# One node pair per turn: fold, own product and projection of a pair brought into a single turn of the convolution loop

## The chip, the cores and the metric

The kernel runs on one core of one Trainium2 chip. Its time is the device time of one execution in microseconds (us), all in float32. Each engine (PE for matrix products, DVE and ACT for elementwise work, POOL, which issues the indirect gathers, and SP, which issues all other transfers) runs its own instruction stream; they meet only at semaphores.

## The reference

The reference is a layer of a graph network in two halves over 12500 nodes and 212500 edges that are sorted by destination. The change lies in the first half, which is cut here to what it computes:

```python
h = silu(edge_scalars @ fc_w1 / sqrt(8)) * 1.679          # 64 per edge
w = h @ fc_w2 / sqrt(64)                                  # 4 x 64 per edge
xg = y[edge_src]                                          # y = x @ lin1, gathered
mids = products of w, xg and edge_attr                    # 8 x 64 per edge
agg = segment_sum(mids, edge_dst)                         # per node
x1 = layernorm(x + sin(pi/8) * self(x) + cos(pi/8) * lin2(agg) / sqrt(20))
```

The second half (graph attention on x1, with a softmax per destination, a layer norm and the residual) starts when the first has stored x1 and its projection `xp = x1 @ lin_w`.

## The kernel before

The first half is the function `convolve_in_order`. Edges are taken in groups of 12 tiles of 128 edges (139 groups); a group is four subs of three tiles, and the edges of a sub fall on at most 32 neighbouring nodes. Three groups (b = 0, 1, 2) make a turn i, and there are 47 turns, the last with one group. A group has six units u = 0 to 5 of two tiles each. In a unit DVE multiplies (`products`, L1340 and L1345) and writes the selection matrices of the next group (`select`, L1325); PE adds the products up over nodes (`add_up`, L1020), hands a sub's sums on to the next sub (`hand_on`, L1037), makes the weights of two units later (`weigh`, L1000), and in units 0 and 1 the hidden layer of the next group (`hidden`, L987). ACT takes the silu (L1181) and copies each finished sub out of PSUM (`copy_out`, L1191). POOL gathers the rows of y, one tile at a time, eight to ten tiles ahead of PE (L970).

SP issues everything else, in one fixed order per group: the loads of a group (`load`, L856 and L861), then the four subs of three groups earlier (`store`, L875 and L877). Since neighbouring subs overlap in the table `sub_sum_rows`, each store waits until the one before it has landed (L872). All of these waits are made by one helper at L112.

Beside the edges runs the work per node. 256 nodes are a pair; there are 49 pairs, 45 of them in the loop and four in a tail after it. For one pair there are, in this order:

1. `load_sums` (SP, L894), which reads the pair's rows of `sub_sum_rows` when every sub of the turns before is stored; `load_x` (SP, L884 and L886) brings x.
2. `fold` (DVE, L1358 and L1359), then `turn_sums` (PE, L1050) twice, each with a copy by `take_sums` (ACT, L1198).
3. `add_self` (PE, L1060 and L1063) and `add_x` (DVE, L1371 and L1373), which raises `pre_done`; `moments` (DVE, L1383) and `root` (ACT, L1204).
4. `normalise` (DVE, L1399), `turn_normed` (PE, L1072), `project` (PE, L1080) twice, with `take_normed` and `take_projected` (ACT, L1211, L1219).
5. `store_pair` (SP, L900, L902, L904).

All PE results of the pairs go through the one PSUM bank of the hidden layer, between the silu of one group and the hidden layer of the next. The units in which these steps stand are written out by hand. Before the change pair i-1 is folded in turn i in group 1, unit 1, its own product is in group 2, unit 2 and `add_x` in group 2, unit 4, and its normalising and projection stand in group 0 of the turn after. The turns 0, 1 and 2 are written out (peeled), 3 to 45 are one hardware loop, and the last is written out again. In the last turn SP calls `load_x` for the four tail pairs ahead of the stores of that turn, and the fourth of them waits at L883 for `pre_done` of pair 44.

Of the kernel before, what the change touches and what calls it, by code (L numbers as in the profile page):

```python
# [49 lines left out]
SUB_TURN = 3  # L50
# [693 lines left out]
def in_subs(eng, body, peeled=3):  # L744

    in_turns(eng, SUB_GROUPS, SUB_TURN, body, peeled)


def convolve_in_order(nc, io, c, y, sums, x1, xpa, att, kept):
# [10 lines left out]
    with Phase(nc, "sub", kept) as ph:  # L760
# [69 lines left out]
        def sums_pair(i):  # L830

            return type(i) is not int or 0 < i <= LOOP_PAIRS

        def normed_pair(i):

            return type(i) is not int or 1 < i <= LOOP_PAIRS + 1
# [9 lines left out]
        with nc.Block(no_gpsimd_drain=True) as block:  # L846
            @block.sync
            def _(sp):
# [72 lines left out]
                def turn(i):  # L921
                    for b in range(SUB_TURN):
# [3 lines left out]
                        if is_pair(i, 0) and b == 0:  # L926
                            weights()
                        if b == 0 and is_pair(i, SUB_TURNS - 1):
# [50 lines left out]
            def _(pe):  # L979
# [104 lines left out]
                def bank_of_hidden(i, b, u, g):  # L1084

                    if normed_pair(i) and b == 0:
                        if u == 2:
                            if has(i, b, 1):
                                pe.wait_ge(silu_done, 2 * g + 4)
                            else:  # L1090
                                pe.wait_ge(pre_done, LOOP_PAIRS)
                            turn_normed(i - 2, 0, psum_h)
                        if u == 3:
                            project(i - 2, 0, psum_h)
                        if u == 4:
                            pe.wait_ge(p_copied, 2 * i - 3)
                            project(i - 2, 1, psum_h)
                    if sums_pair(i) and b == 1:
                        if u == 2:
                            pe.wait_ge(silu_done, 2 * g + 4)  # L1100
                            turn_sums(i - 1, 0, 0, psum_h)
                        if u == 3:
                            pe.wait_ge(turned_copied, 2 * i - 1)
                            turn_sums(i - 1, 1, 0, psum_h)
                    if sums_pair(i) and (b, u) == (2, 2):
                        pe.wait_ge(silu_done, 2 * g + 4)
                        add_self(i - 1, 0, i, psum_h)

                def free_hidden(i, b):

                    if b == 0 and normed_pair(i):
# [2042 lines left out]
```

## Time and profile before

| what | value |
|---|---|
| median of 3 runs | 4607.02 us (4605.85 to 4610.6) |
| the profiled execution, its own time | 4605.85 us |
| its span, first to last instruction | 4604.4 us |
| first half | to about 2453 us, where the attention's first loads are issued |
| PE busy | 4208.1 us (91%) |
| DVE busy | 3601.3 us (78%) |
| POOL busy | 3215.5 us (70%) |
| ACT busy | 1560.0 us (34%) |
| DMA | 649.86 MB, 141 GB/s |

The time runs about 1.45 us past the span, since it also holds what lies around the first and the last instruction. A busy PE in the table is a PE with an instruction under way, not one at its peak. DMA issues of SP are not counted as busy, so SP has no line in the first part of the page; what SP does is read from the timeline of its queue and from its waits. In the page's slices the first half shows PE at nine tenths of busy time almost throughout and a PE clock of nine tenths of full or more.

### The profile page before, as it was taken

Reading aid. Unit: us, or ns where it says so; the run is one execution under the profiler, and the core shown is the slowest. Engines: PE = TensorE matmul, PEld = TensorE weight load, DVE = VectorE, ACT = ScalarE, POOL = GpSimd, SP = SyncE. Lnnn points to the kernel's source line nnn. Section 1 sums busy time; section 2 is a strip of 40 time slices with the busy share of each in tenths; the row PEclk is TensorE's granted clock in tenths of the full one; section 3 lists DMA queues with packets and bytes.
Section 4 is the critical chain, followed back from the end, with each engine's and each line's share of the span. In section 5 each row is a group of like instructions: output and inputs, shape, how many; then the busy total and the mean of one; then the engine's idle time right before and its main releaser. Section 6 shows DMA issues by size and latency. Waiting matters only on the chain. (4 is left out here: it accounts for less than half of the span.)

```text
span 4604.4 us, 116318 instructions
## 1 busy us (share of the span) xinstructions
PE 4208.1 (91%) x33992; PEld 2707.7 (59%) x33992; DVE 3601.3 (78%) x10598; ACT 1560.0 (34%) x3203; POOL 3215.5 (70%) x3385
## 2 busy tenths in 40 slices
PE   6999999999999999999966999899999898999988
PEld 5555554555555555555544677676766666766666
DVE  2777777777777777777754888888888888888887
ACT  4222222222222222222212444444444444444444
POOL 3767676667667767676735777777777777777774
PEclk8999999999999999999987878888888888888887
DMA  7555555555555555555543444444444444444443
GB/s 266 155 152 164 156 151 158 154 150 160 155 150 163 157 150 161 153 154 158 156 129 102 124 125 123 125 123 125 123 124 124 124 124 124 124 124 124 124 124 84
DMA packets 410282, 649.86 MB, mean 141 GB/s; under 512 B 138008, under 2 KB 270442, under 8 KB 410204
## 3 DMA queue, kind: packets, MB, share of 16 engines
q0 software_dynamic: 161120, 444.76, 35.2%
q1 hardware_dynamic: 249084, 204.19, 14.3%
q8 instruction: 32, 0.52, 0.0%
q14 instruction: 46, 0.38, 0.0%
HBM read 546.95 MB, written 101.68 MB: 141 GB/s over the span
## 5 line engine op out<-in xcount | busy, mean ns | idle before, releaser
L970 POOL DMA_INDIRECT sub_xg<-y_rows,sub_meta x1668 | 1599.5, 959 | 683.8 <-issue 476.5
L2335 POOL DMA_INDIRECT ord_xg<-xpa_rows,ord_meta x1666 | 1594.8, 957 | 510.9 <-issue 466.0
L2403 PE MATMUL ord_a<-ord_xg,ord_sel 128*128 128x264 f32 x3332 | 1145.4, 479 | 112.7 <-DVE ord_xg L2766 112.3
L1020 PE MATMUL sub_a<-sub_mids,sub_sel 128*32 128x128 f32 (+1 forms) x13344 | 1013.2, 309 | 116.6 <-DVE sub_mids L1345 116.5
L2403 PEld LDWEIGHTS ord_a<-ord_xg,ord_sel 128*128 128x128 f32 x3332 | 723.6, 238 | 253.2 <-DVE ord_xg L2766 126.4
L1345 DVE TENSOR_TENSOR sub_mids<-sub_w,sub_xg 128x384 f32<-128x384 f32 x1668 | 843.0, 546 | 0.0
L1020 PEld LDWEIGHTS sub_a<-sub_mids,sub_sel 128*32 128x32 f32 x13344 | 443.0, 110 | 519.8 <-issue 268.1
L1340 DVE TENSOR_TENSOR sub_mids<-sub_w,sub_xg 128x256 f32<-128x256 f32 x834 | 350.8, 421 | 374.1 <-PE sub_w L1000 346.4
L1000 PE MATMUL sub_w<-sub_fc,sub_ht 64*128 64x256 f32 x3336 | 592.0, 432 | 0.0
L1037 PE MATMUL sub_a<-sub_agg_s,sub_hand_col 128*32 128x128 f32 (+1 forms) x4440 | 515.7, 304 | 0.0
L2766 DVE TENSOR_TENSOR ord_xg<-ord_xg,ord_prob 128x1024 f32<-128x1024 f32 x476 | 510.2, 1072 | 0.0
L1325 DVE SCALAR_TENSOR_TENSOR sub_sel<-sub_dve,sub_rel,sub_meta 128x128 f32<-128x128 f32 x1668 | 499.2, 340 | 0.2 <-issue 0.2
L1191 ACT ACTIVATE sub_agg_s<-sub_a 128x256 f32<-128x256 f32 x556 | 212.8, 383 | 823.9 <-PE sub_a L1037 803.9
L1000 PEld LDWEIGHTS sub_w<-sub_fc,sub_ht 64*128 64x128 f32 x3336 | 254.1, 186 | 350.5 <-issue 338.9
L2362 PEld LDWEIGHTS ord_i<-ord_ai,ord_sel_t 128*128 128x128 f32 x3332 | 438.3, 211 | 7.8
L2362 PE MATMUL ord_i<-ord_ai,ord_sel_t 128*128 128x8 f32 x3332 | 427.3, 268 | 0.0
L2469 ACT ACTIVATE ord_sel_t<-ord_s 128x512 f32<-128x512 f32 x476 | 257.1, 540 | 470.9 <-PE ord_s L2351 470.9
L2351 PE MATMUL ord_s<-ident,ord_sel 128*128 128x128 f32 x1666 | 281.0, 287 | 58.1 <-ACT ord_sel_t L2469 57.6
L2351 PEld LDWEIGHTS ord_s<-ident,ord_sel 128*128 128x128 f32 x1666 | 191.0, 145 | 196.6 <-issue 183.0
L1181 ACT ACTIVATE sub_ht<-sub_h 128x384 f32<-128x384 f32 x278 | 136.4, 491 | 451.5 <-PE sub_h L987 442.5
L987 PE MATMUL sub_h<-sub_es,sub_fc 128*128 128x384 f32 x556 | 256.5, 543 | 15.8 <-DMA sub_fc<-in_fc_w_dram 15.2
L1037 PEld LDWEIGHTS sub_a<-sub_agg_s,sub_hand_col 128*32 128x32 f32 x4440 | 226.0, 112 | 63.3 <-issue 6.8
(206 smaller groups left out, 4355.0 us busy)
## 6 DMA issues: line engine op xcount, KB each, us to landing
sub_sum_rows<-sub_agg_s SPq DMA_DIRECT2D x556, 64.0 KB
sub_node_rows<-sub_sum_rows SPq DMA_DIRECT2D x49, 640.0 KB, 6.1
sub_xg<-y_rows,sub_meta POOLq DMA_INDIRECT x1668
ord_xg<-xpa_rows,ord_meta POOLq DMA_INDIRECT x1666
ord_x_rows<-x_rows SPq DMA_DIRECT2D x119, 128.0 KB
out_dram<-ord_res SPq DMA_DIRECT2D x119, 128.0 KB
xpa_rows<-sub_proj SPq DMA_DIRECT2D x49, 264.0 KB, 2.0
lin_xt<-in_x_t_dram SPq DMA_DIRECT2D x14, 896.0 KB, 10.5
```

The source lines that it names most:

```text
L970: nc.gpsimd.indirect_dma_start(xg[:, b, k], None, y, bass.IndirectOffsetOnAxis(ids[:, b, 0, k:k + 1], 0))\
L1000: mm = nc.tensor.matmul(psum_w[:, 2 * (u % 2) + h, 0:4 * MUL], ht[part, b, u], fc2[part], start=True, stop=True, skip_group_check=True)
L1020: mm = nc.tensor.matmul(a[ROWS * m:ROWS * (m + 1), 0:w].rearrange("p (q f) -> p q f", f=MUL), sel[:, b, k, m], of, start=(j == 0), stop=False,
L1037: mm = nc.tensor.matmul(psum_a[s % 2][part, 0:w], hand_col[:, b, s, part], before[:, 0:w], start=False, stop=True, skip_group_check=True)
L1325: a = nc.vector.scalar_tensor_tensor(out=sel[:, b, k], in0=ramp.unsqueeze(1).to_broadcast(shape), scalar=rel[:, b, k:k + 1], in1=ea[:, b, ...
L1340: nc.vector.tensor_tensor(mids[:, d:d + 2, 0::7], w[:, :, 0:2], xg[:, b, 2 * u:2 * u + 2, 0:MUL].unsqueeze(2).to_broadcast([P, 2, 2, MUL]) ...
L1345: a = nc.vector.tensor_tensor(mids[:, d + h, 1:7].rearrange("p (q c) f -> p q c f", q=2), w[:, h, 2:4].unsqueeze(2).to_broadcast(shape), x ...
L2335: nc.gpsimd.indirect_dma_start(xg[:, b, k], None, xpa, bass.IndirectOffsetOnAxis(ids[:, b, k:k + 1], 0))\
L2351: last_mm = nc.tensor.transpose(psum_s[:, k % 4], sel[:, b, k], c["ident"][:])
L2362: last_mm = nc.tensor.matmul(psum_i[:, k * HEADS:(k + 1) * HEADS], sel_t[:, k], ai[:, b], start=True, stop=True, skip_group_check=True)
L2403: mm = nc.tensor.matmul(psum_a[b % 2][:, 0:WIDE], sel[:, b, k], xg[:, b, k], start=(k == 0), stop=(k == TILES - 1 and not has(i, b, -1)), ...
L2766: nc.vector.tensor_tensor(x, x, prob[:, k0:k1].unsqueeze(3).to_broadcast([P, k1 - k0, HEADS, HEAD_DIM]), ALU.mult).then_inc(msg_done, k1 - k0)
```

## The change

Pair i-1 is now taken through all of its steps in turn i: the fold goes from group 1, unit 1 to group 0, unit 4, the two turns of the sums from group 1, units 2 and 3 to group 0, units 4 and 5, the own product from group 2 to group 1 (unit 2), `add_x` and the moments likewise (units 4 and 5), and normalising, turning and projecting from group 0 of the next turn to group 2 of the same turn. On ACT the copies and the root move with them. On SP `load_x` goes from behind `load_sums` to the front of the stores of group 2, and `store_pair` of the pair before goes from the end of group 0's stores to behind `load_sums`. Two turns are peeled instead of three. No instruction of the work itself is added or removed.

```diff
-def in_subs(eng, body, peeled=3):
+def in_subs(eng, body, peeled=2):
...
+                        if b == SUB_TURN - 1 and with_pair(i):
+                            load_x(i - 1, 0, None if is_pair(i, 1) else i - 1)
                         if b == 0 and is_pair(i, SUB_TURNS - 1):
                             for n, buf, times, _, _ in tail:
                                 load_x(n, buf, LOOP_PAIRS if times > 1 else None)
                         if has(i, b, -SUB_TURN):
                             store(g - SUB_TURN, b)
-                        if b == 0 and (type(i) is not int or i > 2):
-                            store_pair(i - 3, 0)
-                    if sums_pair(i):
+                    if with_pair(i):
                         load_sums(i - 1, 0, TURN_SUBS * i, None if is_pair(i, 1) else i - 1)
-                        load_x(i - 1, 0, None if is_pair(i, 1) else i - 1)
+                        if not is_pair(i, 1):
+                            store_pair(i - 2, 0)
...
                 def bank_of_hidden(i, b, u, g):
+                    if (b, u) == (0, 4):
+                        pe.wait_ge(silu_done, 2 * g + 4)
+                        turn_sums(i - 1, 0, 0, psum_h)
+                    if (b, u) == (0, 5):
+                        pe.wait_ge(turned_copied, 2 * i - 1)
+                        turn_sums(i - 1, 1, 0, psum_h)
+                    if (b, u) == (1, 2):
                         pe.wait_ge(silu_done, 2 * g + 4)
                         add_self(i - 1, 0, i, psum_h)
+                    if (b, u) == (2, 2):
+                        pe.wait_ge(silu_done, 2 * g + 4)
+                        turn_normed(i - 1, 0, psum_h)
+                    if (b, u) == (2, 3):
+                        project(i - 1, 0, psum_h)
+                    if (b, u) == (2, 4):
+                        pe.wait_ge(p_copied, 2 * i - 1)
+                        project(i - 1, 1, psum_h)
...
                 def with_products(i, b, u):
-                    if normed_pair(i) and (b, u) == (0, 1):
-                        normalise(i - 2, 0, None if is_pair(i, 2) else i - 2, is_pair(i, 2))
-                    if sums_pair(i) and (b, u) == (1, 1):
+                    if (b, u) == (0, 4):
                         fold(i - 1, 0, 0, i, is_pair(i, 1))
                         fold(i - 1, 1, 0, i, is_pair(i, 1))
-                    if sums_pair(i) and (b, u) == (2, 4):
+                    if (b, u) == (1, 4):
                         add_x(i - 1, 0, i, psum_h, is_pair(i, 1))
-                    if sums_pair(i) and (b, u) == (2, 5):
+                    if (b, u) == (1, 5):
                         moments(i - 1)
+                    if (b, u) == (2, 1):
+                        normalise(i - 1, 0, None if is_pair(i, 1) else i - 1, is_pair(i, 1))
```

The bank's guards (`free_hidden`) and ACT's `turn` are rewritten to the same places. What stood in a row and what stands there now is shown for DVE and SP; an ISA or REGISTER_ALU row is a wait's or an address's register work.

DVE in the loop before, in group 1: the products and selections of unit 1, then the fold of both halves of the pair (`sub_node_rows` are the sums that SP loaded, `sub_fold_rows` what the fold writes).

```order
L1340 TENSOR_TENSOR sub_mids<-sub_w,sub_xg 128x2x2x64
L1345 TENSOR_TENSOR sub_mids<-sub_w,sub_xg 128x384 x2
L1325 SCALAR_TENSOR_TENSOR sub_sel<-sub_dve,sub_rel,sub_meta 128x128 x2
L1354 REGISTER_ALU
L1356 ISA
L1358 TENSOR_REDUCE sub_fold_rows<-sub_node_rows 128x64
L1359 COPY sub_fold_rows<-sub_node_rows 128x192
L1358 TENSOR_REDUCE sub_fold_rows<-sub_node_rows 128x64
L1359 COPY sub_fold_rows<-sub_node_rows 128x192
```

DVE in the loop now, in group 0: the products and selections of unit 4, the fold, and unit 5 behind it.

```order
L1334 TENSOR_TENSOR sub_mids<-sub_w,sub_xg 128x2x2x64
L1339 TENSOR_TENSOR sub_mids<-sub_w,sub_xg 128x384 x2
L1319 SCALAR_TENSOR_TENSOR sub_sel<-sub_dve,sub_rel,sub_meta 128x128 x2
L1348 REGISTER_ALU
L1350 ISA
L1352 TENSOR_REDUCE sub_fold_rows<-sub_node_rows 128x64
L1353 COPY sub_fold_rows<-sub_node_rows 128x192
L1352 TENSOR_REDUCE sub_fold_rows<-sub_node_rows 128x64
L1353 COPY sub_fold_rows<-sub_node_rows 128x192
L1329 REGISTER_ALU
L1334 TENSOR_TENSOR sub_mids<-sub_w,sub_xg 128x2x2x64
L1339 TENSOR_TENSOR sub_mids<-sub_w,sub_xg 128x384 x2
```

The four fold instructions are the same; they wait for `sub_node_rows` three units earlier than before.

SP before, from the last store of a turn to the branch of the loop: the sums of the pair (L894), then its x (L884, L886).

```order
L877 DMA sub_sum_rows<-sub_agg_s 32x128
L111 ISA x2
L894 ISA
L894 DMA sub_node_rows<-sub_sum_rows 128x1280
L884 REGISTER_ALU
L884 DMA sub_node_xt<-in_pair_x_t_dram 128x2x256
L886 ISA
L886 DMA sub_node_x<-in_x_dram 128x512
L99 REGISTER_ALU
L99 COMPARE_AND_BRANCH
```

SP now at the same place, from the wait's end on: behind the load of the sums (L890) stand the three stores of the pair before.

```order
L890 ISA
L890 DMA sub_node_rows<-sub_sum_rows 128x1280
L896 ISA
L896 DMA x_rows<-sub_out 128x512
L111 ISA
L898 ISA
L898 DMA xpa_rows<-sub_proj 128x528
L900 ISA
L900 DMA att_rows<-sub_proj_a 128x32
L99 REGISTER_ALU
L99 COMPARE_AND_BRANCH
```

SP now in group 2: the loads of x (L880, L882) stand between the group's own loads and the table of addresses (L865) from which its first store is placed.

```order
L852 DMA sub_meta<-in_sub_meta_dram 128x72
L857 ISA
L857 DMA sub_es<-in_sub_scalars_t_dram 16x768
L111 REGISTER_ALU
L880 ISA
L880 DMA sub_node_xt<-in_pair_x_t_dram 128x2x256
L882 ISA
L882 DMA sub_node_x<-in_x_dram 128x512
L865 ISA
L865 TENSOR_LOAD sub_first
L111 REGISTER_ALU x2
L869 ISA
```

Both SP pieces hold what the loop held before at other places: three stores of a pair came from behind group 0's stores, two loads of x from the turn's end.

## Rows read from the trace of the kernel before

**Rows 1.** Waits of the engines, 349.3 to 2329.5 us: total us, times, longest.

```profile
PEld sub_a L1020 <- DVE sub_mids L1345: 123.0, 70, 4.1
...
DVE sub_fold_rows L1358 <- DMA sub_node_rows<-sub_sum_rows: 74.5, 32, 4.3
```

**Rows 2.** Waits of the SP queue, same stretch; this is the whole answer.

```profile
SPq L112 <- DMA sub_sum_rows<-sub_agg_s: 743.4, 391, 3.1
```

**Rows 3.** Line L894, 300 to 2330 us: issues, ns each, first and last start.

```profile
L894 SPq DMA_DIRECT2D sub_node_rows<-sub_sum_rows x41: 377/378/378, 349.3 to 2329.5; - x41
```

**Rows 4.** Timeline of SP over one turn: start us, us, line, transfer.

```profile
1583.74 0.57 SPq L875 DMA_DIRECT2D sub_sum_rows<-sub_agg_s  x1
...
1587.31 0.38 SPq L894 DMA_DIRECT2D sub_node_rows<-sub_sum_rows  x1
...
1588.59 0.34 SPq L886 DMA_DIRECT2D sub_node_x<-in_x_dram  x1
...
1592.11 0.66 SPq L875 DMA_DIRECT2D sub_sum_rows<-sub_agg_s  x1
...
1595.80 0.58 SPq L875 DMA_DIRECT2D sub_sum_rows<-sub_agg_s  x1
...
1602.80 0.57 SPq L875 DMA_DIRECT2D sub_sum_rows<-sub_agg_s  x1
...
1608.53 0.64 SPq L875 DMA_DIRECT2D sub_sum_rows<-sub_agg_s  x1
...
1619.66 0.57 SPq L875 DMA_DIRECT2D sub_sum_rows<-sub_agg_s  x1
...
1623.55 0.65 SPq L875 DMA_DIRECT2D sub_sum_rows<-sub_agg_s  x1
...
1627.25 0.58 SPq L875 DMA_DIRECT2D sub_sum_rows<-sub_agg_s  x1
...
1637.12 0.38 SPq L894 DMA_DIRECT2D sub_node_rows<-sub_sum_rows  x1
```

**Rows 5.** Timeline of ACT: the copy of the sub stored at 1583.74.

```profile
1571.51 0.38 ACT L1191 ACTIVATE sub_agg_s<-sub_a 128x256 f32<-128x256 f32 x1 [2.11 <-PE sub_a L1037]
```

**Rows 6.** Timeline of DVE: two folds, a turn apart, with idle before.

```profile
1591.53 0.37 DVE L1358 TENSOR_REDUCE sub_fold_rows<-sub_node_rows 128x64 f32<-128x192 f32 x1 [0.31 <-DMA sub_node_rows<-sub_sum_rows]
...
1642.37 0.37 DVE L1358 TENSOR_REDUCE sub_fold_rows<-sub_node_rows 128x64 f32<-128x192 f32 x1 [3.63 <-DMA sub_node_rows<-sub_sum_rows]
```

**Rows 7.** Timeline of DVE: products of group 0 unit 4, group 1 unit 1.

```profile
1036.92 0.42 DVE L1340 TENSOR_TENSOR sub_mids<-sub_w,sub_xg 128x256 f32<-128x256 f32 x1 [0.90 <-PE sub_w L1000]
...
1045.50 0.42 DVE L1340 TENSOR_TENSOR sub_mids<-sub_w,sub_xg 128x256 f32<-128x256 f32 x1 [1.30 <-PE sub_w L1000]
```

**Rows 8.** Timeline of SP at the end of the first half.

```profile
2329.46 0.38 SPq L894 DMA_DIRECT2D sub_node_rows<-sub_sum_rows  x1
...
2335.40 0.47 SPq L886 DMA_DIRECT2D sub_node_x<-in_x_dram  x1
2357.09 0.38 SPq L884 DMA_DIRECT2D sub_node_xt<-in_pair_x_t_dram  x1
...
2358.83 0.64 SPq L875 DMA_DIRECT2D sub_sum_rows<-sub_agg_s  x1
...
2362.96 0.58 SPq L875 DMA_DIRECT2D sub_sum_rows<-sub_agg_s  x1
...
2400.56 0.37 SPq L894 DMA_DIRECT2D sub_node_rows<-sub_sum_rows  x1
```

**Rows 9.** Timeline of DVE there: last fold, last add_x, first tail fold.

```profile
2333.60 0.37 DVE L1358 TENSOR_REDUCE sub_fold_rows<-sub_node_rows 128x64 f32<-128x192 f32 x1 [2.13 <-DMA sub_node_rows<-sub_sum_rows]
...
2356.55 0.47 DVE L1373 SCALAR_TENSOR_TENSOR sub_pre<-sub_h,pair_factor,sub_node_x 128x192 f32<-128x192 f32 x1
...
2404.41 0.37 DVE L1358 TENSOR_REDUCE sub_fold_rows<-sub_node_rows 128x64 f32<-128x192 f32 x1 [18.43 <-DMA sub_node_rows<-sub_sum_rows]
```

More of the change, by code:

```diff
@@ L828, in stored_subs, with with_pair @@
             return 32 * (n + 1)
-        def sums_pair(i):
+        def with_pair(i):
             return type(i) is not int or 0 < i <= LOOP_PAIRS
-        def normed_pair(i):
-            return type(i) is not int or 1 < i <= LOOP_PAIRS + 1
         def pair_rows(table, n):
@@ L1084, in bank_of_hidden @@
                 def bank_of_hidden(i, b, u, g):
[L1086 to L1105, printed above, removed]
+                    if (b, u) == (0, 4):
+                        pe.wait_ge(silu_done, 2 * g + 4)
+                        turn_sums(i - 1, 0, 0, psum_h)
@@ L1109, in free_hidden @@
+                    if (b, u) == (2, 4):
+                        pe.wait_ge(p_copied, 2 * i - 1)
+                        project(i - 1, 1, psum_h)
                 def free_hidden(i, b):
-                    if b == 0 and normed_pair(i):
-                        pe.wait_ge(pre_done, i - 1)
-                    if b == 1 and normed_pair(i):
+                    if b == 0 and with_pair(i) and not is_pair(i, 1):
                         pe.wait_ge(p_copied, 2 * i - 2)
-                    if b == 2 and sums_pair(i):
+                    if b == 1 and with_pair(i):
@@ L1116, in free_hidden @@
                         pe.wait_ge(turned_copied, 2 * i)
+                    if b == 2 and with_pair(i):
+                        pe.wait_ge(pre_done, i)
                 def turn(i):
@@ L1145, in turn @@
                                 hidden(g + 1, after, after_i, u, False)
-                            bank_of_hidden(i, b, u, g)
+                            if with_pair(i):
+                                bank_of_hidden(i, b, u, g)
                 in_subs(pe, turn)
@@ L1226, in turn @@
                         silu(0, 0, 1, True)
-                    first = is_pair(i, 2)
-                    past = None if first else i - 2
+                    first = is_pair(i, 1)
+                    past = None if first else i - 1
                     for b in range(SUB_TURN):
@@ L1239, in turn @@
                         copy_out(g, b, i, 1)
-                        if b == 0 and normed_pair(i):
-                            take_normed(i - 2, psum_h, first)
-                            take_projected(i - 2, 0, 0, past, psum_h)
-                        if b == 1 and sums_pair(i):
-                            take_sums(i - 1, 0, psum_h, is_pair(i, 1))
-                            take_sums(i - 1, 1, psum_h, is_pair(i, 1))
+                        if b == 2 and with_pair(i):
+                            take_normed(i - 1, psum_h, first)
+                            take_projected(i - 1, 0, 0, past, psum_h)
                         copy_out(g, b, i, 2)
-                        if b == 0 and normed_pair(i):
-                            take_projected(i - 2, 1, 0, past, psum_h)
+                        if b == 0 and with_pair(i):
+                            take_sums(i - 1, 0, psum_h, first)
+                        if b == 2 and with_pair(i):
+                            take_projected(i - 1, 1, 0, past, psum_h)
                         copy_out(g, b, i, 3)
-                        if b == 2 and sums_pair(i):
+                        if b == 0 and with_pair(i):
+                            take_sums(i - 1, 1, psum_h, first)
+                        if b == 1 and with_pair(i):
                             root(i - 1)
@@ L1435, in turn @@
                                     select(g + 1, after, k)
-                            with_products(i, b, u)
+                            if with_pair(i):
+                                with_products(i, b, u)
                 in_subs(dve, turn)
```

## The prediction, made before the changed kernel was run

> **What bounds the kernel now.** The page says PE, with 91% of busy time. The waits were read next, over the loop turns of the first half. PE's weight loads there lose 123.0 us to late products of DVE, and DVE's fold loses 74.5 us to the rows of `sub_sum_rows` that SP loads, in 32 of 40 turns [rows 1]. So something behind SP is late in most turns, though PE is nearly always busy. The SP queue's own waits are the telling view: 391 waits, all of them for the landing of the store before, 743.4 us, and not one for ACT's copies, for gathers, or for any engine [rows 2]. A queue that never waits for the work it serves is behind it all the time. That shows directly: the sub stored at 1583.74 had been copied by ACT at 1571.51, 12.2 us before [rows 4, 5]. SP goes round in 49.5 us, (2329.5 - 349.3) / 40 [rows 3]. DVE's side needs less: from fold to fold 1642.37 - 1591.53 = 50.8 us, of which it sat idle 3.6 in front of the second one, so 47.2 us of own work with all that PE and POOL make it wait [rows 6]. The turn is therefore as long as SP's chain of twelve stores, each some 3.5 us from issue to issue, plus its loads; PE and DVE run about 2 us a turn faster and are stopped each turn at the fold, the one place where they wait for SP. The fold starts 4.2 us after the load's issue when it waits (1587.31 to 1591.53) [rows 4, 6].
>
> **The change part by part, in the loop.** For PE, DVE and ACT every instruction of a pair is issued once per turn as before, in the same sequence and, from the own product on, at the same distances from one another; only the fold moves closer to it. What is new for them is where they are stopped. The fold comes three units earlier, which is 1045.50 - 1036.92 = 8.6 us of DVE's time [rows 7]. If SP keeps its pace, the fold must still wait until SP has loaded the sums, so PE and DVE fall back once by about 8.6 us against SP, in the first turns, and from then on lose the same 2 us or so per turn as now. That costs nothing as long as SP stays behind ACT's copies: 12.2 us of distance less 8.6 leaves 3.6 us, still positive, so SP should still find every copy ready. Behind the waiting fold stand the products of unit 5 on DVE, and PE's turning of the sums and unit 5 wait for these; both have the 2 us to spare that SP's pace gives them. I take 0 for this; a gain is excluded, since SP's pace is what the turn has, and the loss is bounded by the third rival.
>
> For SP the two moved blocks cost issue time and nothing that hides it, but the same in both places. The three stores of a pair: the first store of group 1 stands 1608.53 - 1602.80 = 5.7 us behind its predecessor, that of group 2, which has no such block ahead, 1623.55 - 1619.66 = 3.9, so 1.8 us. The two loads of x: 1.3 us, from 1587.69 to 1588.93 [rows 4]. Both stay once per turn: 0 in sum. What can change is how long the stores behind them take to land. Today the sums (640 KB) and x (512 KB) are issued in one go, and the store spacing behind them is 1595.80 - 1592.11 = 3.7 us, the same as 1627.25 - 1623.55 = 3.7 of group 2, which has neither ahead [rows 4]. In the new order the 512 KB stand directly ahead of group 2's first store. That occurs once in the trace, at the end: loads at 2357.09, store at 2358.83, the next store 4.1 us later, 2362.96 [rows 8]. That is 0.4 us above 3.7. The other side is the spread of SP's own round, 49.8 us in the turn shown against a mean of 49.5, so 0.3 less is possible if the smaller burst behind the sums helps. With 44 turns the bounds are -13 and +19 us. I take 0, since the spacing that is there in the loop today, behind a burst twice as large, shows no addition.
>
> The Trainium skill, "DMA: Bandwidth & Descriptors", section "Queues, rings and completion order", says that on each DMA engine descriptors are consumed in ring order, and the section "Anatomy of one DMA" gives bytes / 436e9 for the moving; by these a store right behind 512 KB would stand back by up to an estimated 1.2 us, 53 us over 44 turns, a total near 4656. The trace shows a third of it at the one place where the order occurs, so I leave that out of the sum.
>
> One turn fewer is peeled. Turn 2 then runs in the loop; DVE and PE may lose some time where the loop is entered, one turn earlier than now, which they do now too, and SP, behind as it is, doesn't see it: 0.
>
> **The change at the end of the first half.** Here the order matters. In the last turn SP issues three tail pairs' x and then stands from 2335.87 to 2357.09, since the fourth may only be loaded when `add_x` of pair 44 is done, and that ends at 2356.55 + 0.47 = 2357.02 [rows 8, 9]. Behind it in the queue are twelve stores, and then the sums of three tail pairs, issued at 2400.56. DVE has been idle for 18.4 us when they come, and the tail of the half hangs on them. The new order has `add_x` of pair 44 in group 1, six units behind its fold instead of nine. Before it is 2357.02 - 2333.60 = 23.4 us from the fold [rows 9]. Three units are worth up to 8.6 us, which bounds the new stretch by 14.8 from below, and 23.4 bounds it from above. The large pieces, turning the sums and the own product, stay in, and behind a stop DVE's units come faster than on the average, so I take two thirds of the 8.6, 5.7, and have 17.7. The fold itself starts later by the 1.3 us of x that now stand ahead of the last `load_sums` of the loop, at 2334.9. So SP goes on at 2352.6 in place of 2357.1, 4.5 us earlier. Pair 43's three stores are no longer among what follows: between 0 and 1.8 us less, I take 1, since a store's landing covers part of them. Against it, PE and POOL are 8.6 us further back than now, so the last gathers run beside about three more of these stores, and beside gathers the spacing is 3.7 where it is (2400.56 - 2362.96) / 12 = 3.1 on the average of the end [rows 8]: 2 us more. In sum the tail's sums are issued 3.5 us earlier; bounds -9 (14.8 taken, 1.8 saved, nothing given back) and +2. All that follows to the end of the half hangs on this, and the second half, which isn't touched, starts that much sooner.
>
> **Sum.** 4605.85 us of the profiled execution, whose span is 4604.4, less 3.5 at the end, plus 0 in the loop: 4602.3. The profiled run was 1.2 us under the median of 4607.02, so 4603.5.
>
> **The rivals.**
> First, the collision: the loads of x ahead of group 2's first store delay its landing in every turn. For it speaks the 4.1 us spacing at the end [rows 8], against it the 3.7 behind today's larger burst [rows 4]. It gives 4603.5 + 19 = 4622. It decides from (9.2 + 3.5) / 44 = 0.3 us a turn on, where the loss at the end of the sum passes what can be measured.
>
> Second, relief: with x no longer behind the sums and the pair's stores no longer between two groups, SP's round becomes shorter by up to 0.3 us, and the end gains more. 4603.5 - 13 = 4590. For it speaks that SP's landings are the whole of the pace, 1.9 us each (743.4 / 391) [rows 2]; against it that the bytes and their queue are the same.
>
> Third, the queue runs dry. The 3.6 us left between copy and store is a difference of two single rows; where it falls under the time that a store needs from its copy, about 1 us, SP waits for ACT, ACT for PE, PE for DVE, and DVE at the fold for SP. Then the round is closed and any jitter of one is added to all. Each 1 us by which the distance is too small costs 1 us per turn, 44 us: 4647. Against it: PE's side has 2 us a turn to spare, so it can only run dry after being stopped.
>
> Fourth, the pace isn't SP's store chain but comes from how the fold stops DVE; then an earlier fold gives PE's own 47.2 us per turn, 2.3 x 44 = 101 us less, 4506. SP's lack of any other wait speaks against it [rows 2].
>
> **Chances.** The forecast (SP's pace unchanged, the end shortened) 0.47, its own range 4595 to 4611; collision 0.20; relief 0.20; dry queue 0.09; fold as pacemaker 0.04. What a measurement of this kernel can tell from no change is 0.2%, 9.2 us, so 4597.8 to 4616.2. Faster: relief 0.20, the fourth 0.04, and 0.06 of the forecast's own spread at the end, 0.30. Slower: 0.16 of the collision (the rest stays under 9 us), the dry queue 0.09, 0.03 of the forecast: 0.28. Same: 0.42. The range leaves out the fourth rival and most of the third: 4588 to 4634.
>
> **What the new profile would show.** The load of the sums every 49.5 us; SP's waits again only for landings of stores; DVE's wait for `sub_node_rows` about as long in total as now (60 to 100 us), now in front of a fold in unit 4 of group 0; the distance from copy to store down to 3 to 6 us from 12. The spacing of group 2's first two stores tells the first two rivals from the forecast: 3.7, or 4.1 and more, while the round tells them in sum. Waits of SP for ACT's copies inside the loop would show the third. At the end, SP's gap in front of the fourth load of x should be about 4 us shorter. The forecast is wrong if the round leaves 49.2 to 49.8, or if the tail's first sums don't come earlier against the last one of the loop.

## The result, and the profile after

The changed kernel takes 4830.15 us (median of 3 runs, 4830.02 to 4835.05) against 4607.02 before: a ratio of 1.0487, 95% interval 1.0468 to 1.0505, so 223 us or 4.9% slower. The forecast was 4603.5 with a range of 4588 to 4634, and a chance of 0.28 for slower. It was wrong in size and, by its likeliest case, in kind. The span of the profiled execution is 4835.6 us.

Where the time went is seen first in the load of the pair's sums, the row that answers to [rows 3]. From 300 to 2600 us:

```profile
L890 SPq DMA_DIRECT2D sub_node_rows<-sub_sum_rows x42: 381/381/382, 317.5 to 2555.8; - x42
```

That is (2555.8 - 317.5) / 41 = 54.6 us a turn against 49.5. Over the 44 turns from the first to the last load of the loop the difference is 225 us, of the 231 by which the two spans differ. The end of the half and the second half keep their lengths within 5 us each.

The second view is SP's queue of waits, 300 to 2500 us (us in total, times, longest), which answers to [rows 2]:

```profile
SPq L112 <- DMA sub_sum_rows<-sub_agg_s: 739.1, 401, 3.0
SPq L112 <- DMA sub_xg<-y_rows,sub_meta: 215.0, 117, 2.7
SPq L112 <- ACT sub_agg_s L1184: 5.2, 17, 0.9
```

The store landings are as before, and ACT's copies cost 5.2 us in all (the dry queue of the third rival did not come). New is the second row: SP waits for landed gathers. This is the guard at the head of `load(g)` (L848 to L853 after the change): the edge data of group g go into the buffer of group g-3, which is free when the last gather of g-3 has landed. In the kernel before that wait has no row at all. The timeline shows why. First the kernel before (start us, us), SP's load of a group and POOL's last gather of the group three earlier:

```profile
1592.62 0.95 POOL L970 DMA_INDIRECT sub_xg<-y_rows,sub_meta  x1 [0.31 <-issue]
...
1606.55 0.35 SPq L856 DMA_DIRECT2D sub_meta<-in_sub_meta_dram  x1
```

SP comes 13.9 us behind the gather; it would have had to wait only if it came within some 3.3. Over turns 8 to 43 the mean distance is 14.4, 15.0 and 12.3 us for groups 0, 1 and 2. Now one turn of the changed kernel, SP and, where marked, POOL and DVE:

```profile
1519.17 0.38 SPq L890 DMA_DIRECT2D sub_node_rows<-sub_sum_rows  x1
...
1523.92 0.37 DVE L1352 TENSOR_REDUCE sub_fold_rows<-sub_node_rows 128x64 f32<-128x192 f32 x1 [4.80 <-DMA sub_node_rows<-sub_sum_rows]
...
1529.09 0.96 POOL L967 DMA_INDIRECT sub_xg<-y_rows,sub_meta  x1 [4.95 <-PE sub_a L1017]
...
1534.41 0.96 POOL L967 DMA_INDIRECT sub_xg<-y_rows,sub_meta  x1 [0.30 <-issue]
...
1537.77 0.38 SPq L852 DMA_DIRECT2D sub_meta<-in_sub_meta_dram  x1
...
1550.30 0.57 SPq L871 DMA_DIRECT2D sub_sum_rows<-sub_agg_s  x1
...
1552.40 0.96 POOL L967 DMA_INDIRECT sub_xg<-y_rows,sub_meta  x1 [0.30 <-PE sub_a L1017]
...
1555.78 0.38 SPq L852 DMA_DIRECT2D sub_meta<-in_sub_meta_dram  x1
...
1557.70 0.36 SPq L882 DMA_DIRECT2D sub_node_x<-in_x_dram  x1
1559.12 0.64 SPq L871 DMA_DIRECT2D sub_sum_rows<-sub_agg_s  x1
1563.02 0.58 SPq L871 DMA_DIRECT2D sub_sum_rows<-sub_agg_s  x1
...
1573.69 0.38 SPq L890 DMA_DIRECT2D sub_node_rows<-sub_sum_rows  x1
```

Both loads stand 3.4 us behind the last gather of the group three earlier (1534.41 to 1537.77, 1552.40 to 1555.78). Over turns 8 to 43 the distance is 3.3 us on the average in group 2 and never under 3.2, so this is what a load shows that waited for the landing. Behind the waiting load of group 2 stand four stores whose sums ACT copied 6.5 us before or more, on the average, then the load of the pair's sums, and for that waits the fold. The fold stops PE, PE's progress frees the slots of the gathers (POOL idle for 4.95 us at 1529.09), and the gathers free the load. It is one closed loop, a ring, and its four pieces fill the turn: load of sums to fold 4.8, fold to the last gather of the third group 28.5, gather to load 3.4, load to the next load of sums 17.9, in sum 54.5 us. The spacing of the stores says the same. Eleven of the twelve places in a turn change by -0.3 to +0.6 us on the average (turns 8 to 43); the one in front of group 2's first store goes from 3.9 to 9.0. Of its 5.1 us 1.3 are the loads of x, which leaves 3.8 for the guard. The guard binds in group 1 too, but does not show there: the place in front of group 1's first store keeps its 5.7 us, since the three stores of a pair (1.8 us) have left it.

The engines' waits, 349.3 to 2555.8 us, answer to [rows 1]:

```profile
DVE sub_fold_rows L1352 <- DMA sub_node_rows<-sub_sum_rows: 196.8, 40, 6.1
...
PE sub_h L1047 <- DVE sub_fold_rows L1353: 153.3, 39, 5.1
```

DVE's 74.5 us at the fold have become 197, and PE stops at each fold, 3.9 us a time. This stop has a second price, which the granted clock (the third column from the right) of the stretches around the fold of 1523.92 shows:

```profile
350.00:2200.00 1850.00, 1670.27 (x17344) 895.23 (x17336) 1282.47 (x3755) 440.69 (x949) 1171.76 (x1219) 0.94 0.49 141
1516.00:1520.00 4.00, 4.00 (x50) 1.90 (x48) 2.08 (x6) 0.63 (x2) 3.09 (x4) 1.00 0.50 132
1520.00:1524.00 4.00, 0.78 (x5) 0.30 (x4) 0.08 (x1) 0.14 (x1) 3.08 (x4) 1.00 0.96 281
1524.00:1528.00 4.00, 2.71 (x26) 1.86 (x27) 4.00 (x13) 0.60 (x1) 0.14 (x1) 0.56 0.64 212
1528.00:1532.00 4.00, 4.00 (x26) 1.88 (x25) 2.17 (x7) 0.96 (x2) 1.92 (x2) 0.59 0.20 56
1532.00:1536.00 4.00, 4.00 (x37) 1.85 (x36) 2.38 (x8) 0.90 (x3) 1.92 (x2) 1.00 0.35 101
```

Behind the stop PE is back at work, but for eight microseconds at little over half of full speed: mostly the lower of its two levels, 1.2 GHz. The kernel before, over the same stretch:

```profile
350.00:2200.00 1850.00, 1766.14 (x19169) 951.18 (x19172) 1415.58 (x4155) 486.24 (x1047) 1292.55 (x1349) 0.99 0.53 156
```

So of the 54.6 us, 0.06 or some 3.3 us are clock, against 0.01 or 0.5 us of 49.5 before: 2.8 us a turn more.

### The profile page after: what moved, and what is told of

It reads as the page before. It is cut to its first block and busy times, and to the rows that moved or that the text cites. A ratio compares the mean times of both kernels' runs of the same rounds, so it can differ in the third digit from the quotient of the medians.

```text
span 4835.6 us, 116304 instructions
## 1 busy us (share of the span) xinstructions
PE 4315.2 (89%) x33992; PEld 2763.0 (57%) x33992; DVE 3606.2 (75%) x10598; ACT 1561.9 (32%) x3205; POOL 3223.8 (67%) x3385
## 5 line engine op out<-in xcount | busy, mean ns | idle before, releaser
L1017 PE MATMUL sub_a<-sub_mids,sub_sel 128*32 128x128 f32 (+1 forms) x13344 | 1039.9, 315 | 66.5 <-DVE sub_mids L1339 66.4
L997 PE MATMUL sub_w<-sub_fc,sub_ht 64*128 64x256 f32 x3336 | 610.1, 444 | 0.0
L1034 PE MATMUL sub_a<-sub_agg_s,sub_hand_col 128*32 128x128 f32 (+1 forms) x4440 | 536.9, 313 | 0.0
```

The costliest lines, as they stand in the source:

```text
L997: mm = nc.tensor.matmul(psum_w[:, 2 * (u % 2) + h, 0:4 * MUL], ht[part, b, u], fc2[part], start=True, stop=True, skip_group_check=True)
L1017: mm = nc.tensor.matmul(a[ROWS * m:ROWS * (m + 1), 0:w].rearrange("p (q f) -> p q f", f=MUL), sel[:, b, k, m], of, start=(j == 0), stop=False,
L1034: mm = nc.tensor.matmul(psum_a[s % 2][part, 0:w], hand_col[:, b, s, part], before[:, 0:w], start=False, stop=True, skip_group_check=True)
```

## The experiments

The first eight were chosen to settle the guard, the last four to price what was left. Each ratio is to the kernel before on the same chip. Runs 1 to 4, 5 to 8, 9 and 10, and 11 and 12 share a chip each, and on these the kernel before took 4604.9, 4616.4, 4606.8 and 4616.9 us, so times from different chips compare only to about 10 us.

**1. The guard taken off the head of the stores.** The changed kernel with the load of group g between the second and third store of g-3, so that two stores (6 to 7 us) pass ahead of the guard.

```diff
                     for n in range(GROUP_SUBS):
+                        if n == 2 and between is not None:
+                            between()
                         wait_alone(sp, copied, GROUP_SUBS * g + n + 1)
```

> The changed kernel with one edit: SP issues the loads of group g (sub_meta, sub_es) between the second and the third sub's store of group g-3 instead of ahead of the first. Theory (gather guard): these loads wait until all gathers of group g-3 have landed, and the changed kernel's SP loses 215 us in 117 such waits, with the four stores and the load of the sums behind them. Here the two first stores go ahead of the guard and it should be found met: waits of SP for sub_xg under 20 us, the round of the load of the sums back from 54.6 to 49.5 us, 4605 us in all (4590 to 4640). Rival 1 (the copies of ACT are what the closed round hangs on): no gain, near 4830. Rival 2 (the loads of x ahead of group 2's stores collide with them): no gain, near 4830.

Measured: 4536.72 us, ratio 0.9852 (0.9833 to 0.9870) to the kernel before. SP's waits, 300 to 2240 us:

```profile
SPq L112 <- DMA sub_sum_rows<-sub_agg_s: 598.4, 385, 3.7
SPq L112 <- ACT sub_agg_s L1186: 73.2, 75, 2.0
```

The row for the gathers is gone, and with it 293 us; the loads now stand 7 to 12 us behind their gathers. So the guard is the cause of the loss, but my 4605 was too high by 68: the round (the time from one load of sums to the next) is 47.9 us, less than the 49.5 before. Between two stores the issue of a load falls into the landing that SP waits for anyway. That gain is not the change's, as run 6 shows.

**2. SP's new order alone**, in the kernel before:

```diff
+                        if b == SUB_TURN - 1 and sums_pair(i):
+                            load_x(i - 1, ...)
...
-                        if b == 0 and (type(i) is not int or i > 2):
+                        if b == 0 and is_pair(i, SUB_TURNS - 1):
                             store_pair(i - 3, 0)
...
                         load_sums(i - 1, ...)
-                        load_x(i - 1, ...)
+                        if type(i) is not int or i > 2:
+                            store_pair(i - 3, 0)
```

> The kernel before, in which only SP's order is that of the change (x of the pair ahead of group 2's stores, the three pair stores behind the load of the sums); the fold and all else stay where they were. Gather guard: the fold in group 1, unit 1 leaves SP 12.2 us behind the last gather, 1.3 us of moved issues don't touch that, so 4607 us within 20. Rival 2 (collision of the loads of x with the stores): about 4830, since the order on the queue is the changed one.

Measured: 5158.52, ratio 1.1203 (1.1183 to 1.1223). My expectation had overlooked who waits for the pair's store. DVE's waits, 300 to 2240 us:

```profile
DVE sub_out L1402 <- DMA x_rows<-sub_out: 431.7, 31, 14.8
```

There is one buffer for the normalised rows, and `normalise` in group 0 of the next turn now waits for a store that stands at this turn's end, 14 us a turn. The guard binds here as well (SP waits 197.0 us for gathers, 92 times), though the fold is in its old place; that PE is held back by `normalise` is the probable reason. The run says nothing of the rivals; it says that the two halves of the change can't be taken apart here.

**3. SP's old order** under the engines' new places, in the loop the reverse of the diff above.

> The changed kernel in which only SP's order is that of before. Gather guard: the fold stays early, the guard still binds, but 1.3 us of issue for x no longer lie between the guard of group 2 and the load of the sums: round 53.3 instead of 54.6 us, 4830 - 44 x 1.3 = 4773 us. Rival 2 (collision): 4607 us. Rival 1 (copies): 4830 or a little less.

Measured: 5600.12, ratio 1.2156 (1.2131 to 1.2182), a miss of the same sort. SP's waits, 300 to 2240 us:

```profile
SPq L112 <- DVE sub_out L1392: 422.2, 27, 17.4
SPq L112 <- DMA sub_sum_rows<-sub_agg_s: 408.5, 265, 2.4
SPq L112 <- ACT sub_proj_a L1212: 288.1, 27, 10.7
```

The pair's stores stand in the queue before their data are made, and all that is behind them waits too, 26 us a turn. Run 3 is the strongest case of what this study found: a wait at the head of SP's queue costs everyone whose transfer is behind it. Run 2 is the other side of it: a store that stands late in the queue holds up the engine that needs its buffer.

**4. The gathers further ahead**, LEAD from 10 tiles to 12 in the changed kernel. The gathers then land earlier before the guard asks for them, and nothing else changes.

> The changed kernel in which POOL may gather 12 tiles ahead of PE instead of 10 (LEAD 12), nothing else. Gather guard: the last gather of each group is issued one unit of PE's work earlier, 2.6 us, so each guard opens 2.6 us earlier; the closed round shortens by up to that, 54.6 to 52.0 us, 4830 - 44 x 2.6 = 4716 us. Rival 1 (copies) and rival 2 (collision): no change, 4830 us.

Measured: 4680.33, ratio 1.0160 (1.0137 to 1.0182), and the guard's row, 300 to 2240 us, falls to

```profile
SPq L112 <- DMA sub_xg<-y_rows,sub_meta: 80.7, 36, 2.6
```

Of the four pieces of the loop only one moves: fold to gather 28.4 to 25.1 us, the rest within 0.2. The round is 51.4. Two tiles are one of the 18 units of a turn, 54.6 / 18 = 3.0 us, and the piece shrinks by 3.3. That is the closed loop's answer, somewhat more than the 2.6 us (4716 us) that I had expected.

**5. x behind the pair's stores** at the end of the turn in the changed kernel, in place of ahead of group 2's stores. This tells the first rival (collision) from the loop.

> The changed kernel with one edit: SP issues the two loads of x behind the pair's three stores, at the turn's end, instead of ahead of group 2's first store. Gather guard: between the guard of group 2 and the load of the sums there are 1.3 us of issue less, so the closed round is 53.3 us instead of 54.6 and the time 4830 - 44 x 1.3 = 4773 us; SP's wait for gathers stays (about 200 us in 300 to 2500 us). If the transfer of x ahead of the store were the cause (collision), the time would go back to about 4607 us.

Measured: 4766.01, ratio 1.0317 (1.0289 to 1.0346); the collision would have made it about 4607. The piece from load to load of sums falls from 17.6 to 15.9 us and the round from 54.6 to 53.0: the 1.3 us of issue come out of the loop, little more.

**6. The kernel before with the edit of run 1** (the last turn excepted, where `load_x` of the tail stands between).

> The kernel before with the edit that repaired the changed one: the loads of group g between the second and the third sub's store of group g-3 (in the last turn they stay ahead of everything, since there a load of x in front of them waits for work that needs them). SP's own round is the pace here, and the issue of the loads now falls into the time in which SP waits for a store to land: 49.5 us become about 47.9, as with the changed kernel, 4607 - 44 x 1.6 = 4537 us. If the change of places of the pair steps itself brings something, this is slower than the changed kernel with the same edit (4537 us); my theory says equal within 10 us.

Measured: 4533.19, ratio 0.9810 (0.9789 to 0.9832), a round of 47.7. The old places are as good as the new ones or better: of run 1's gain nothing belongs to the change.

**7. Three peeled turns** in the changed kernel (`peeled=3`).

> The changed kernel with three turns peeled instead of two. Gather guard: 4830 us, within 5. If the loop entry or code loading had a part in the loss: below 4820.

Measured: 4838.85, ratio 1.0475 (1.0446 to 1.0504), with the round at 54.6: peeling has no part in it.

**8. SP relieved further.** Run 6 with the pair's x loads and three stores issued by ACT.

```diff
                         copy_out(g, b, i, 3)
+                        if b == 0 and sums_pair(i):
+                            act_load_x(i - 1, ...)
...
                         copy_out(g, b, i, 1)
+                        if b == 2 and normed_pair(i):
+                            act_store_pair(i - 2)
```

> As the kernel before with the loads between the stores, and the pair's loads of x and its three stores are issued by ACT instead of SP (x behind the fourth copy of group 0, the stores behind the second copy of group 2), the tail's stay on SP. SP's round loses another 3.1 us of issue and is no longer the pace: PE and DVE's own 47.2 us are, 4607 - 44 x 2.3 = 4506 us, and the end of the half, where SP stood behind, gets shorter too: 4480 to 4515. If ACT's 3 us of issue hold up its copies and silus, PE gets longer waits and it is 4537 or more.

Measured: 4531.46, ratio 0.9810 (0.9788 to 0.9832); the round 47.5, where 4506 was expected. SP's waits, 300 to 2240 us:

```profile
SPq L112 <- DMA sub_sum_rows<-sub_agg_s: 470.0, 424, 3.9
SPq L112 <- ACT sub_agg_s L1189: 333.4, 337, 2.7
```

SP now waits for ACT's copies in most stores, so it is no longer the pace, and the round stays: 47.5 us is what PE's side needs. ACT's own 3 us of issue might have a part in that here, but run 9 has the same 47.5 without them, and there the fold never waits for SP. It is the floor that these runs show for the order of the kernel before.

**9 and 10. The block at the end of the half.** In runs 6 and 1 SP stands in the last turn until `add_x` of pair 44, for the fourth tail pair's x. That load is moved behind the loads of the tail's sums, in run 6 (run 9) and in run 1 (run 10).

```diff
-                            for n, buf, times, _, _ in tail:
-                                load_x(n, buf, LOOP_PAIRS if times > 1 else None)
+                            for n, buf, times, _, _ in tail[0:-1]:
+                                load_x(n, buf, None)
...
                             load_sums(n, buf, TURN_SUBS * i, None)
+                        load_x(tail[-1][0], tail[-1][1], LOOP_PAIRS)
```

> The kernel before with the loads between the stores (as in the sixth run), and in the last turn of the half the fourth tail pair's load of x, which waits for add_x of pair 44, put behind the loads of the tail's sums instead of ahead of the twelve stores. In the sixth run SP stood at it until 2280.5 us, and issued the tail's sums at 2324.4, while ACT had copied the last sub of that turn by 2284.1. The theory of the in-order queue (what stands at the head of SP's queue holds back all that is behind it, needed or not) expects the twelve stores to follow ACT's copies, so the tail's sums at about 2291 to 2296, some 30 us earlier, and the whole at 4533 - 30 = 4503, 4495 to 4515. The rival, that the tail then hangs on PE (the gathers and subs of pair 45's last turn), expects the sums earlier but the half's end moved by less than 10 us: 4523 to 4533.

> The changed kernel with the loads between the stores (as in the first run) and the same edit at the end of the half. There SP stood at the fourth tail load of x until 2282.8 and issued the tail's sums at 2328.2. The theory of the in-order queue expects the same gain as in the run beside this one, about 30 us, so 4537 - 30 = 4507, 4497 to 4520; the rival, that PE bounds the tail, expects 4527 to 4537. Since its fold and add_x stand earlier, the difference to the run beside this one tells what the change's order is worth at the end of the half once neither guard nor this block is in the way: the forecast on record had 3.5 us in its favour.

Measured: 4504.08, ratio 0.9773 (0.9756 to 0.9790), the fastest of all; and 4521.09, ratio 0.9809 (0.9791 to 0.9826). SP's timelines, run 6 (standing from 2250.64 on), then run 9:

```profile
2250.64 0.62 SPq L888 DMA_DIRECT2D sub_node_x<-in_x_dram  x1
2280.52 0.38 SPq L886 DMA_DIRECT2D sub_node_xt<-in_pair_x_t_dram  x1
...
2324.39 1.32 SPq L896 DMA_DIRECT2D sub_node_rows<-sub_sum_rows  x3
```

```profile
2239.45 0.37 SPq L896 DMA_DIRECT2D sub_node_rows<-sub_sum_rows  x1
...
2299.47 1.32 SPq L896 DMA_DIRECT2D sub_node_rows<-sub_sum_rows  x3
```

From the loop's last load of sums to the tail's it is 60.0 us in run 9 against 79.4 in run 6. So the block was worth 19 us, not 30; the rest of the 29 us between their spans (4532.1 to 4502.8) is 5.6 us up to the loop's last load of sums, where the two kernels are the same, 1 from the tail's sums to the end of the half and 3 in the second half. The expected 4503 is met partly by luck.

Run 10 missed its 4507 (4497 to 4520). It is 17 us above run 9, and this is the fair price of the change with both hindrances away. Its stretch from loop to tail is 54.7 us, 5.3 shorter than run 9's, and its last load of sums in the loop stands at 2258.9 against 2239.4, 19.5 later: a round of 47.9 against 47.5, probably since the fold, three units nearer to the load, still waits for it at times (15.6 us in 18 waits; none in run 9).

**11 and 12. The clock.** The changed kernel with products that nobody reads ahead of PE's wait for the fold, four (run 11) or eight (run 12) of them.

```diff
                         pe.wait_ge(silu_done, 2 * g + 4)
+                        for _ in range(4):
+                            nc.tensor.matmul(psum_h[:, 0:4 * P], c["ident"][:], c["lin2"][:, 0:4],
+                                             start=True, stop=True, skip_group_check=True)
                         turn_sums(i - 1, 0, 0, psum_h)
```

> The changed kernel, its order untouched, with four products of 512 columns that nobody reads put ahead of PE's wait for the fold (into the bank that the turned sums overwrite). The trace of the changed kernel shows PE stopped for 3.8 us at the fold and then at a granted clock of 0.56 and 0.59 for the next two stretches of 4 us; over 350 to 2200 us the clock is 0.94 against 0.99 before. A round of 54.6 at 0.94 holds 3.3 us of clock. The clock theory: PE's way from the fold to the next gathers lies in the closed loop, so the slow stretch lengthens it in full; with PE active for about half of the stop the clock stays up, as it does before the change, where the stops at the fold are 2.3 us on the average; the round falls by up to 3.3 us, the time by up to 145 us, to 4685 to 4740. The rival: the slow clock is only a sign of the stop, hidden by the eight to ten tiles that the gathers run ahead; the clock then rises and the time stays at 4830.

> The same with eight such products, some 3.5 us of the 3.8 us stop. The clock theory expects a granted clock of 0.98 or more over 350 to 2200 us and the whole of the clock's part back, 4685 (4670 to 4710); if four products already hold the clock up, the same as the run beside this one or a few us more, since a stop that gets shorter is then overrun by the products. The rival expects 4830. In both theories the guard's waits on sub_xg stay, since their cause, the fold's distance to the loads, is untouched.

Measured: 4762.40, ratio 1.0312 (1.0287 to 1.0336), and 4814.22, ratio 1.0426 (1.0402 to 1.0451). In run 11 the row of the stretch 350 to 2200 us, with the clock third from the right, is

```profile
350.00:2200.00 1850.00, 1771.03 (x18148) 934.40 (x18146) 1321.16 (x3873) 453.12 (x976) 1204.64 (x1258) 0.99 0.51 145
```

and PE's wait at the fold, 349.3 to 2480 us,

```profile
PE sub_h L1047 <- DVE sub_fold_rows L1356: 20.0, 32, 1.3
```

I had taken a product of 512 columns for half of what it takes. In run 12's timeline the eight last

```profile
1509.82 7.13 PE L1086 MATMUL sub_h<-lin,ident 128*128 128x512 f32 x16
```

7.1 us, some 3.5 more than the stop, and push PE back by that; four fill it nearly exactly. So run 11 is the test and run 12 a marred one. With the clock back at 0.99 the round falls by 1.7 us, all of it in the piece from fold to gather (28.4 to 26.6), the median by 68 us (4830.15 to 4762.40) and the span by 74 (4835.6 to 4762.0). Both theories of the expectation were too simple: the slow clock costs real time, but only 1.7 of the 2.8 us a turn that came back. The rest is probably covered where POOL issues gathers back to back, at its own 1.26 us apart, as at the end of that piece; this is argued, not tested. Run 12 has the clock at 1.00 and lies 52 us above run 11: what fills the stop must be shorter than the stop. The comparison with "stops of 2.3 us" in the kernel before was also off: those are DVE's waits for the sums. PE has no row of waits at the fold there; it stops at the products behind it, for 2 us and more about every second turn, and falls to the lower clock there too, as the last section shows. In both runs the guard's waits stay (140.5 us in run 11), as both theories had it.

## Why the prediction was wrong

- **What bounds the kernel.** Right, and confirmed: SP's chain was the pace, with some 2 us a turn to be had. Runs 8 and 9 show PE's side at 47.5 (47.2 was estimated, from one turn; the means give 49.5 - 74.5 / 40 = 47.6), and run 6 1.8 us of SP's 49.5 saved by moving two loads.
- **The fold three units earlier costs nothing.** This step failed, and the loss comes from it. The reasoning was that PE's side falls back against SP by 8.6 us and that 12.2 us of distance to ACT's copies leave 3.6. But the copies are not the only thing that SP takes from PE's side. `load(g)` needs the gathers of g-3, whose issue follows PE. Before, the load stood 12.3 us (mean, group 2; the least 9.5) behind the last gather, and 3.3 are needed, so 9.0 us were free on the average and 6.2 at the least. The fold asked for 8.6, and the loads of x, now inside the ring, for 1.3 more. I read "SP has no row of waits for gathers" [rows 2] as "SP doesn't depend on them". It meant that the dependence had slack, and the slack was to be measured as that of the copies was. The copies' own check held: the shortest mean lag is 2.6 us.
- **"They fall back once."** The step after it: a one-time loss is one only while the loop is open. When the guard binds, the fold's wait comes back through gathers and load to the fold, and every us in the ring is paid 44 times. The kernel before gives an estimate of the ring: load of sums to fold 4.6, fold to gather 16.8 and 8.6 for the three units, gather to load 3.3, load to the next load of sums 15.9 and 1.3 of x, in sum 50.5 us, already 1.0 more than SP's 49.5. The measured 54.6 lies 4.1 above that: 3.0 in the piece from fold to gather (28.4), of which run 11 gives 1.8 to the clock, 0.6 in the landing of the sums and 0.5 behind the load. What makes up the 1.2 us of the long piece that the clock does not explain was not traced. The third rival named this mechanism, with ACT's copies in the place of the gathers; it was priced for 1 us of shortage, and the working never asked which link is the shortest.
- **SP's moved blocks sum to 0.** As issue time they do. But 1.3 us of x went from the turn's end, where the load of sums does not wait for it, to a place inside the ring, and run 5 gets 1.6 of it back. The collision behind 512 KB is small: the spacing from group 2's first to its second store is 3.84 us on the average, 0.24 more than before, less than the 0.4 read from [rows 8]. The prediction worked out an estimated 1.2 us for it from the Trainium skill, "DMA: Bandwidth & Descriptors", sections "Queues, rings and completion order" and "Anatomy of one DMA"; the second gives its bytes / 436e9 for the DMAs that GpSimd issues, and x is issued by SP. Of this estimate one fifth is seen here. Where the rest goes no run shows; x is issued 1.4 us ahead of the store (1557.70 to 1559.12), so part of it may be through by then.
- **The end of the half, -3.5 us.** Not there: from the loop's last load of sums to the tail's first 71.7 us against 71.1.

```profile
2555.85 0.38 SPq L890 DMA_DIRECT2D sub_node_rows<-sub_sum_rows  x1
...
2580.90 0.38 SPq L880 DMA_DIRECT2D sub_node_xt<-in_pair_x_t_dram  x1
...
2627.57 1.32 SPq L890 DMA_DIRECT2D sub_node_rows<-sub_sum_rows  x3
```

  The fourth load of x comes 25.1 us behind the last load of sums, where it was 27.6 [rows 8]: 2.5 us gained where 4.5 were taken. From there on it takes 46.7 us where it was 43.5: 3.2 lost where 1 was taken. The signs were right and both sizes too kind. One term of the sum was also miscounted: from the second store (2362.96) to the load of the sums (2400.56) there are 11 steps and not 12, so 3.4 us each and not 3.1 [rows 8]. Runs 9 and 10, without that block, show 5.3 us for the change.
- **Peeling: 0.** Right (run 7).
- **The clock.** Not in the prediction at all. The page of the profile had PE nearly always busy, and no step asked what a stop of 4 us does to what comes after it. It is 68 of the 223 us by the medians (run 11; 74 of 231 by the spans). The Trainium skill, "TensorE: Matmul & The Clock Gate", section "HAM oscillation — how this bites in real kernels", says that idle gaps between bursts of products put the array back to its lower clock; the trace agrees, 1.00 before the stop of 3.8 us and 0.56 after it.
- **The range.** It reached to 4634. The dry queue stood at 4647 for 1 us of shortage; with 5 us, which the size of the shift (8.6) allowed, it would have been over 4800.

In sum: a loop closed by the guard, worth 293 us against the same kernel with the guard out of the way (run 1; some 80 of them are what the same edit gives the kernel before, run 6, so some 210 are the guard's), and within it the 68 us that the slow clock adds.

## What to carry to other kernels

A queue that issues for everyone takes its place in every ring that runs through it. Before a step is moved against such a queue, list all that the queue waits for, the guards that never show in its waits above all, and measure for each the distance between release and use; the shortest one decides, and a shift near its size is paid in each turn. Order within the queue is worth as much as its length: here two stores ahead of a load instead of four behind it gave 1.9%, and a load with a late condition, moved behind what could go, gave some 0.4% more (the 19 us of run 9), while moving the pair's work forward cost 17 us (run 10 against run 9). A profile in which a wait is absent is evidence of slack, not of independence.

## What the runs showed of the hardware

- PE's clock: a stop of 3.8 us at the fold is followed by stretches of 4 us at 0.56 and 0.59 of full clock. Nine folds spread over the loop show 0.50 to 0.66 in the four us from the fold on and 0.50 to 0.75 in the next four. In the kernel before PE stops behind the fold, in about every second turn, and shorter stops were followed by the lower clock too: in the four us behind a stop of 2.05 us that ended at 504.03 it was 0.57, behind 3.05 (901.24) 0.50, behind 2.42 (1200.96) 0.62, but behind 2.19 (750.66) 1.00. Its mean is 0.99 since there are fewer of them. With throw-away products in the stop of the changed kernel the mean is 0.99 (run 11) and 1.00 (run 12).
- A gather's issue to a load that waited for its landing: 3.3 us on the average (3.27 to 3.41 in group 2 of the changed kernel). The 640 KB of sums from issue to landing are 5.1 us (4.4 to 5.6) in the changed kernel, where the fold always waits for them.
- A store that waits for the one before: 2.88 us apart where nothing else is in the way (group 0's third store in the changed kernel, 2.86 to 2.90 in all turns), some 3.5 us in group 2, where gathers run beside it. Twelve of these are most of a turn, and 47.5 us of PE's work hide them only just.
- The second half, the same in all kernels here, took 2109 to 2117 us from its first load of x rows to the end. Differences under 8 us between single executions are therefore not read as effects.
